# Causal attention cut to the visible columns, expert weights queued behind the scatters, and normalizations copied out by two engines

## What was changed

Five things. (1) A function of its own for the causal attention: 20 units written out instead of a loop over the blocks, each over the columns up to and including its own block (125, 250, 375, 500, 626), with as many transposes and value products; it writes its result instead of adding to a cleared one. The graph convolutions keep the old function. (2) `normalize` copies one half of the features with ScalarE and the other with VectorE, and the first four blocks are released before the fifth is turned. (3) In the three stages of experts only the first tile's weights are issued ahead of the wait for the scatter; those of tiles 1 and 2 follow behind the token loads of their tile. (4) In the first of these stages ScalarE waits for the scatter before it issues three other loads (`load_pairs`, 1375 KB each). (5) In the last stage the rows to be scattered stand in five buffers instead of two, lent by a tensor that is no longer in use there.

```diff
 # normalize
+                dve.wait_ge(turned, 1)
+                scale = 1.0 if weight is None else weight[:, 1:2]
+                v.tensor_scalar(xT[:, 1, 0:4 * NP], P[:, 2, 0:4 * NP], scale, None, ALU.mult)
+                dve.wait_ge(turned, 2)
+                v.tensor_scalar(xT[:, 1, 4 * NP:NODES], P[:, 3, 0:NP], scale, None, ALU.mult)
...
-                turn(k, pe, xn, 0, normed).then_inc(turned, 1)
+                for b in range(NB):
+                    pe.wait_ge(normed, b + 1)
...
+                    if b >= 3:
+                        last.then_inc(turned, 1)
...
                 act.wait_ge(turned, 1)
-                for m in range(KD):
-                    scale = 1.0 if weight is None else weight[:, m:m + 1]
-                    a.activation(xT[:, m, 0:4 * NP], P[:, 2 * m, 0:4 * NP], ACT.Copy, scale=scale)
-                    a.activation(xT[:, m, 4 * NP:NODES], P[:, 2 * m + 1, 0:NP], ACT.Copy, scale=scale)
+                a.activation(xT[:, 0, 0:4 * NP], P[:, 0, 0:4 * NP], ACT.Copy, scale=scale)
+                act.wait_ge(turned, 2)
+                a.activation(xT[:, 0, 4 * NP:NODES], P[:, 1, 0:NP], ACT.Copy, scale=scale)
 # moe0_tiles and moe2_tiles (moe3_tiles alike, with one load of weights a tile)
-                for t in range(RING):
-                    first(t)
-                    second(t)
+                first(0)
+                second(0)
                 sp.wait_ge(scattered, 16 * NB * TOP)
                 for t in range(RING):
                     tokens(t)
+                    if t:
+                        first(t)
+                        second(t)
 # moe0_tiles
             def _(act):
+                act.wait_ge(scattered, 16 * NB * TOP)
                 for c in range(12, 15):
                     load_pairs(k, nc.scalar, c)
 # causal_attention
+    UNITS = NB * H
+    width = lambda u: NC if u // H == NB - 1 else (u // H + 1) * NP
...
+                        t.matmul(P[0:NP, 2 * s, 0:width(u)], q, k.kT[:, h // 2, 0:width(u)], start=True, stop=False)
+                        m = t.matmul(P[0:NP, 2 * s, 0:width(u)], k.ident16[0:NP, 0:NP], neg[:, d, 0:width(u)],
+                                     start=False, stop=True)
...
+                    for j in range(d + 1):
+                        m = t.matmul(P[s * HD:(s + 1) * HD, 6 + s, 0:NP], k.v[:, j, vcols[u % H]:vcols[u % H] + HD],
+                                     wT[s][:, j, :], start=(j == 0), stop=(j == d))
...
+                    chain(vec.tensor_reduce(top[:, s, 0:1], given, AX.XY if u // H == NB - 1 else AX.X, ALU.max))
...
+                    vec.scalar_tensor_tensor(w[s][:, 0:n], e[s][:, 0:n], 1.0, times[:, d, 0:n], ALU.mult, ALU.mult,
+                                             accum_out=den[:, s, 0:1]).then_inc(weighed, 1)
...
 # moe2_attention
-        attention(k, "causal", k.qs, k.kT, k.v, [0, 0, 64, 64], k.oT_padded, neg, causal)
+        causal_attention(k, [0, 0, 64, 64], neg, causal)
 # moe3_tiles
-        hr = [k.sb(f"moe3_rows{s}", [NP, H]) for s in range(2)]
+        hr = [k.wconv[0:NP].rearrange("p i a n -> p (i a n)")[:, b * H:(b + 1) * H] for b in range(NB)]
...
-                    if b >= 2:
-                        act.wait_ge(scattered[b % 2], 16 * (b // 2))
                     for half in range(2):
-                        nc.scalar.activation(hr[b % 2][:, half * 512:(half + 1) * 512], P[0:NP, 2 * (b % 2) + half, :],
+                        nc.scalar.activation(hr[b][:, half * 512:(half + 1) * 512], P[0:NP, 2 * (b % 2) + half, :],
                                              ACT.Copy).then_inc(rows_ready, 1)
```

More of the change, by code:

```diff
@@ L576, in _ @@
                                         ALU.mult).then_inc(normed, 1)
+                dve.wait_ge(turned, 1)
[3 more added lines that the diff above has]
+                v.tensor_scalar(xT[:, 1, 4 * NP:NODES], P[:, 3, 0:NP], scale, None, ALU.mult)
             @block.tensor
             def _(pe):
-                turn(k, pe, xn, 0, normed).then_inc(turned, 1)
+                for b in range(NB):
+                    pe.wait_ge(normed, b + 1)
+                    for m in range(KD):
+                        last = nc.tensor.transpose(P[:, 2 * m + b // 4, (b % 4) * NP:(b % 4 + 1) * NP],
+                                                   xn[:, b, m * 128:(m + 1) * 128], k.const[0:NP, C_ID:C_ID + NP])
+                    if b >= 3:
+                        last.then_inc(turned, 1)
             @block.scalar
@@ L586, in _ @@
                 a.activation(rs[:, 1, :], rs[:, 0, :], ACT.Sqrt).then_inc(root, 1)
+                scale = 1.0 if weight is None else weight[:, 0:1]
                 act.wait_ge(turned, 1)
-                for m in range(KD):
-                    scale = 1.0 if weight is None else weight[:, m:m + 1]
-                    a.activation(xT[:, m, 0:4 * NP], P[:, 2 * m, 0:4 * NP], ACT.Copy, scale=scale)
-                    a.activation(xT[:, m, 4 * NP:NODES], P[:, 2 * m + 1, 0:NP], ACT.Copy, scale=scale)
+                a.activation(xT[:, 0, 0:4 * NP], P[:, 0, 0:4 * NP], ACT.Copy, scale=scale)
+                act.wait_ge(turned, 2)
+                a.activation(xT[:, 0, 4 * NP:NODES], P[:, 1, 0:NP], ACT.Copy, scale=scale)
     k.stack = k.all
@@ L1767, in rgcn, with causal_attention, scores, _ @@
     rgcn_layer(k, 1)
+def causal_attention(k, vcols, neg, times):
+    nc, P = k.nc, k.psum
+    H, HD = 4, 64
+    SC = HD ** -0.5
+    UNITS = NB * H
+    width = lambda u: NC if u // H == NB - 1 else (u // H + 1) * NP
+    with ExitStack() as st:
+        k.stack = st
+        top = k.sb("causal_top", [NP, 2, 2])
+        e = [k.sb(f"causal_exp{s}", [NP, NC]) for s in range(2)]
+        w = [k.sb(f"causal_weights{s}", [NP, NC]) for s in range(2)]
+        wT = [k.sb(f"causal_weightsT{s}", [NP, NB, NP]) for s in range(2)]
+        den = k.sb("causal_den", [NP, 2, 3])
+        top_ready, exped, weighed, divided, turned, wT_ready, step = (
+            k.sem(f"causal_{s}") for s in ("top_ready", "exped", "weighed", "divided", "turned", "wT_ready", "attn_step"))
+        scored, mixed, taken = ([k.sem(f"causal_{n}{s}") for s in range(2)] for n in ("scored", "mixed", "taken"))
+        def scores(u):
+            s = u % 2
+            if u // H == NB - 1:
+                return P[0:NP, 2 * s:2 * s + 2, 0:HC], lambda t: t[:, 0:NC].rearrange("p (a n) -> p a n", a=2)
+            return P[0:NP, 2 * s, 0:width(u)], lambda t: t[:, 0:width(u)]
+        with nc.Block() as block:
+            @block.tensor
+            def _(pe):
+                t = nc.tensor
+                def score(u):
+                    d, h, s = u // H, u % H, u % 2
+                    q = k.qs[:, s, h // 2, d * NP:(d + 1) * NP]
+                    if d == NB - 1:
+                        for half in range(2):
+                            at = slice(half * HC, (half + 1) * HC)
+                            t.matmul(P[0:NP, 2 * s + half, 0:HC], q, k.kT[:, h // 2, at], start=True, stop=False)
+                            m = t.matmul(P[0:NP, 2 * s + half, 0:HC], k.ident16[0:NP, 0:NP], neg[:, d, at], start=False,
+                                         stop=True)
+                    else:
+                        t.matmul(P[0:NP, 2 * s, 0:width(u)], q, k.kT[:, h // 2, 0:width(u)], start=True, stop=False)
+                        m = t.matmul(P[0:NP, 2 * s, 0:width(u)], k.ident16[0:NP, 0:NP], neg[:, d, 0:width(u)],
+                                     start=False, stop=True)
+                    m.then_inc(scored[s], 1)
+                def mix(u):
+                    d, s = u // H, u % 2
+                    pe.wait_ge(wT_ready, u + 1)
+                    if u >= 2:
+                        pe.wait_ge(taken[s], u // 2)
+                    for j in range(d + 1):
+                        m = t.matmul(P[s * HD:(s + 1) * HD, 6 + s, 0:NP], k.v[:, j, vcols[u % H]:vcols[u % H] + HD],
+                                     wT[s][:, j, :], start=(j == 0), stop=(j == d))
+                    m.then_inc(mixed[s], 1)
+                score(0)
+                score(1)
+                for u in range(UNITS):
+                    if u + 2 < UNITS:
+                        pe.wait_ge(exped, u + 1)
+                        score(u + 2)
+                    if u:
+                        mix(u - 1)
+                    pe.wait_ge(divided, u + 1)
+                    for j in range(u // H + 1):
+                        m = t.transpose(P[0:NP, 4 + j // 4, (j % 4) * NP:(j % 4 + 1) * NP],
+                                        w[u % 2][:, j * NP:(j + 1) * NP], k.const[0:NP, C_ID:C_ID + NP])
+                    m.then_inc(turned, 1)
+                mix(UNITS - 1)
+            @block.scalar
+            def _(act):
+                a = nc.scalar
+                def exps(u):
+                    act.wait_ge(top_ready, u + 1)
+                    given, part = scores(u)
+                    a.activation(part(e[u % 2]), given, ACT.Exp, bias=top[:, u % 2, 1:2], scale=SC).then_inc(exped, 1)
```

(56 more changed lines are left out.)

## The computation

```python
x = x + L0_gnn(layernorm(x), edge_index, ...)
x = x + L0_ffn(layernorm(x), ...)          # top-2 of 8 experts, 256 -> 1024 -> 256
...
x = x + L2_ffn(layernorm(x), ...)          # causal attention, then top-2 of 8 experts
...
x = x + L3_ffn(layernorm(x), ...)          # 256 -> 1024, then one of 8 experts, 1024 -> 256

# in L2_ffn: 4 heads of 64
scores = einsum('bhtd,bhsd->bhts', q, k) / sqrt(64)
scores = where(causal, scores, -1e30)
att = softmax(scores, axis=-1)
y = einsum('bhts,bhsd->bhtd', att, v)
```

## The kernel as it stood

| | before |
|---|---|
| median of 3 runs | 2031.52 us |
| profiled execution, its own time | 2029.77 us |
| profiled execution, span | 2027.9 us |
| granted TensorE clock, mean | 0.875 |
| busy: TensorE matmul | 1570.4 us (77%) |
| busy: VectorE | 1051.1 us (52%) |
| busy: ScalarE | 534.4 us (26%) |
| busy: GpSimd | 652.7 us (32%) |
| DMA, mean rate | 144 GB/s |

### Profiler output for the unedited kernel

How to read it: one execution, slowest core, us unless ns; L and a number is a source line. 1 busy time by engine, 2 the same in 40 slices (tenths; PEclk the granted TensorE clock), 3 DMA queues, 4 the chain that set the end, 5 groups by cost and what they waited for, 6 DMA issues and landing times. The chain is left out here.

```text
span 2027.9 us, 25969 instructions
## 1 busy us (share of the span) xinstructions
PE 1570.4 (77%) x7691; PEld 1185.3 (58%) x7692; DVE 1051.1 (52%) x2866; ACT 534.4 (26%) x1112; POOL 652.7 (32%) x463
## 2 busy tenths in 40 slices
PE   5777698989817965558999979719884899997465
PEld 3654475766617963335767757618772466666454
DVE  6999887878662323232322357612212588881111
ACT  3655233343302310200000003301100266652000
POOL 2544056576544454612000000020002477750001
PEclk8999798989858987779999979859986899998577
DMA  7940541313157964206585610046762466650365
GB/s 277 355 138 0 189 149 2 85 2 85 1 200 234 341 192 62 43 6 203 202 232 202 215 42 1 0 158 208 254 196 69 129 201 201 201 157 22 108 219 184
DMA packets 165282, 292.40 MB, mean 144 GB/s; under 512 B 82982, under 2 KB 121106, under 8 KB 154954
## 3 DMA queue, kind: packets, MB, share of 16 engines
q1 hardware_dynamic: 74842, 234.15, 33.9%
q0 software_dynamic: 89920, 52.89, 12.4%
q10 hardware_dynamic: 432, 4.22, 0.5%
HBM read 239.16 MB, written 51.63 MB: 143 GB/s over the span
## 5 line engine op out<-in xcount | busy, mean ns | idle before, releaser
L792 POOL DMA_INDIRECT cells<-cell_add,cell x165 | 333.2, 2020 | 337.6 <-DMA cells<-cell_add,cell 126.8
L1613 POOL DMA_INDIRECT edge_rows<-node_tables,e_srci x168 | 166.4, 991 | 99.2 <-issue 50.5
L1733 PE MATMUL psum<-rgcn_all_h,rgcn_cells 125*125 125x256 f32 x800 | 175.5, 381 | 9.0 <-DVE rgcn_cells L1690 9.0
L1733 PEld LDWEIGHTS psum<-rgcn_all_h,rgcn_cells 125*125 125x125 f32 x800 | 151.2, 189 | 35.6 <-issue 13.2
L1106 POOL DMA_INDIRECT sorted_tokens<-xn,slot x20 | 24.9, 1243 | 422.2 <-POOLq L1024 399.1
L635 PE MATMUL psum<-kT,q_halves 128*125 128x313 f32 x352 | 121.5, 433 | 3.5 <-PEq L804 2.3
L2282 DVE TENSOR_TENSOR edge_pre<-psum,edge_rows 128x512 f32<-128x512 f32 x168 | 112.4, 683 | 9.1 <-PE psum L2187 9.0
L1982 PE MATMUL psum<-moe_tokens,moe_first 128*114 128x128 f32 x816 | 100.0, 286 | 15.9 <-DMA moe_first<-in_moe_first 12.3
L519 PE MATMUL psum<-const,xn 125*128 125x125 f32 x100 | 24.0, 422 | 113.9 <-DVE xn L575 109.4
L1982 PEld LDWEIGHTS psum<-moe_tokens,moe_first 128*114 128x114 f32 x816 | 97.7, 190 | 20.9 <-DMA moe_first<-in_moe_first 17.4
L1115 POOL DMA_INDIRECT moe_back<-sorted_results,slot x15 | 18.4, 1227 | 275.7 <-DMA sorted_results<-moe_y 271.8
(11 more groups left out here) (454 smaller groups left out, 3311.9 us busy)
## 6 DMA issues: line engine op xcount, KB each, us to landing
cells<-zeros SPq DMA_DIRECT2D x2, 12500.0 KB, 60.9
rgcn_cells<-cells SPq DMA_DIRECT2D x40, 625.0 KB, 3.9
rgcn_more_cells<-cells SPq DMA_DIRECT2D x40, 625.0 KB, 5.1
moe_first<-in_moe_first SPq DMA_DIRECT2D x17, 1369.0 KB, 15.2
moe_first<-in_moe_first SPq DMA_DIRECT2D x17, 1030.0 KB, 8.6
pairs<-key_rows SPq DMA_DIRECT2D x12, 1375.0 KB, 10.6
moe_second<-in_moe_second SPq DMA_DIRECT2D x12, 1152.0 KB, 7.0
moe_wd<-in_moe_down SPq DMA_DIRECT2D x12, 1152.0 KB, 7.8
```

What stands on the lines that cost most here:

```text
L792: k.nc.gpsimd.indirect_dma_start(out=k.cells[n % 2], out_offset=bass.IndirectOffsetOnAxis(ap=k.cell[:, n:n + 1], axis=0), in_=k.cell_add[: ...
L1613: k.nc.gpsimd.indirect_dma_start(out=rows[:, :], out_offset=None, in_=table, in_offset=bass.IndirectOffsetOnAxis(ap=index[:, n:n + 1], axi ...
L1733: m = t.matmul(P[0:NP, 4 + b // 2, (b % 2) * D:(b % 2 + 1) * D], near[u % 4][0:NP, r * NODES + b * NP:r * NODES + (b + 1) * NP], ah[j % 2] ...
```

## On the chip

New time over old: 0.9732, so faster.

| | before | after |
|---|---|---|
| median of 3 runs | 2031.52 us | 1972.14 us (1968.97 to 1976.54) |
| ratio after / before | | 0.9732, 95% interval 0.9687 to 0.9778 |
| span of the profiled execution | 2027.9 us | 1974.7 us |
| granted TensorE clock, mean | 0.875 | 0.879 |
| busy: TensorE / VectorE / ScalarE | 1570.4 / 1051.1 / 534.4 us | 1548.9 / 1044.0 / 516.4 us |

What follows compares the result with a forecast made beforehand. Every stage lies on the path, so gains add: attention 15, normalizations 10, third block's experts 12, first block's 10, last stage 13, sum 60 us, giving 1971 us; 1950 to 1996 held 8 times in 10.

Steps and rivals of the forecast that it cites:

- Attention, 15 us forecast: Causal attention: units average 375 of 626 columns; 14 us from narrower work, 2 for clearing and extra unit, minus 1.
- 14 us on narrower work of VectorE: Causal attention: reduction, masked product and scaling lose 0.7 us a unit, 14 us over 20 units.
- the 1 us taken off for small units that wait for hand-overs: Causal attention: small units wait for hand-overs between engines, which costs 1 us of the gain.
- the 2 us for the clearing and the odd extra unit: Causal attention: dropping the clearing and the odd extra unit gives 2 us more.
- Normalizations, 10 us forecast: Twelve normalizations: copies shared by two engines and released a block early give about 0.9 us each, 10 us.
- Third block's experts, 12 us forecast: With one tile's weights ahead, the scatter lands sooner and TensorE starts 13 us earlier; gain 12 us.
- about 5 us: Third block's experts: time in which the scatter should land with only one tile's weights ahead.
- later weights arrive about as they are needed: Third block's experts: the weights issued later hardly delay their tiles, so 12 us of a 13 us earlier start stay.
- First block's experts, 10 us forecast: DMA is full before the first tile; tiles waiting for weights give back part of the earlier start; gain 10 us.
- Last stage, 13 us forecast: Five buffers end ScalarE's 12.45 us wait; tokens come some 18 us earlier, deferred weights take back 5; gain 13 us.
- the deferred weights take 5 us back: Last stage: weights moved behind the scatter cost 5 of the 18 us by which tokens come earlier.
- The way to end slower: Three expert stages: scatters land no sooner, late weights cost some 32 us against 25 saved, 2039 us; chance of slower 0.03.

Runs made afterwards that it cites:

- unchanged: Profiled executions, of the kernel before and of experiments, in which that stage's code is the one of before; third block's experts took 195.7 to 204.3 us there (four).

## Review

### Why the prediction was right, and where its terms were wrong

The forecast was 60 us faster, 1971 us; 1972.14 was measured. It added up five gains, each in a stage of its own on the path. That much was right: every stage became shorter, the third block's experts only by the mean of three executions that scatter widely. That the sum came out within 1 us is luck: the attention gave 8.7 us and the last stage some 2 us more than forecast, the first block's experts 7.4 us and the third block's some 3 us less.

The main cause of the outcome, the largest of the five, is the attention over the visible columns. Put into the kernel before by itself, it took 23.7 us out of its stage (114.3 to 90.6 us between two fixed marks), and the kernel took 1996.7 us instead of 2027.83. Written out in the same way but over all columns, the stage lost 5.4 us, so some 18 us of the 23.7 are the columns.

- **Attention, 15 us forecast, 23.7 measured: mis-sized.** The mechanism was right, and so was its main term: 14 us on narrower work of VectorE were forecast. Against the same code over all columns, the mean reduction became 0.27 us shorter, the masked product 0.26 and the scaling 0.13, which is 13.2 us over 20 units. The first term that failed is the 1 us taken off for small units that wait for hand-overs: TensorE's part shrinks with the columns too, and VectorE's wait for scores fell by 4.8 us (7.3 to 2.5 us in all) instead of growing. The second is the 2 us for the clearing and the odd extra unit, in place of which 5.4 were measured. Of these, 2.8 us lie ahead of the first score, where the two clearing writes took 1.4 us, and VectorE waited 1.4 us less for a value product that TensorE had made at a granted clock of 0.50 before and made at 1.00 now; the other 2.6 us lie at the two ends of the row of units. For VectorE's instructions the section on the trn2 errata in the Trainium skill, page "VectorE: DVE Perf Modes", gives (N + 151) / 0.96 ns for a float32 addition of two tensors; the reduction here comes near it, 281 ns measured against 288 at 125 columns and 800 to 809 against 809 at 626.
- **Normalizations, 10 us forecast, some 8 to 13 by estimate: in line, not shown alone.** Three gaps between square roots with little else in them became 0.9, 1.1 and 0.7 us shorter. Twelve of these make 8 to 13 us, an estimate from those three. A longer gap, of 74 us in both kernels, shows no gain, and no run had the shared copies alone.
- **Third block's experts, 12 us forecast, 9 measured with wide scatter.** TensorE started 15 us earlier, since the scatters landed in 4.9 us instead of 14.1; "about 5 us" was forecast. The forecast put the weights in the same queues as the scatters. In the trace the packets of the weights are in queue q1 and those of the scatters in q0, so what they share is the 16 DMA engines. The doubtful step is that later weights arrive about as they are needed. With the loads of the later tiles left out a tile took 7.8 us, with them 8.6 to 9.9 under either order, so the stage is paced by its weights. How much of the 15 us is paid back varied: the stage took 180.5, 192.3 and 200.9 us in three executions of one code, against 200.2 as the mean of unchanged. The price of the late weights in this stage stays open.
- **First block's experts, 10 us forecast, 2.6 measured: one wait missing.** The forecast had the weights give back a part of the earlier start, and they did: TensorE started 13.4 us earlier, the second tile then waited for its weights, and the last results were stored 7.8 us earlier. The step that failed is what it left out, the engine behind the store. GpSimd, which has to gather the results, was still at its adds for a later layer, and the gather moved by only 2.6 us. With five of these 32 adds moved to a later stage the gather followed the store again, and 7.1 us were gained in this stage.
- **Last stage, 13 us forecast, 15.2 measured.** Five buffers alone gave 10.7; with the order of the weights as well it was 15.2, and unchanged executions differ by up to 7.6. One step was wrong: the tokens did not come 18 us earlier. The last scatter went out 17.1 us earlier, but the tokens could be read only 11.5 us earlier, because the last of five scatters back to back needed 12.8 us from its issue to its landing. That the deferred weights take 5 us back does not show: from TensorE's start to the gather it took 66.9 us, and 66.7 to 73.9 in unchanged executions.
- **The way to end slower**, scatters paced by their own row writes so that they land no sooner, is refuted for the token scatters: 14.1 to 4.9 us. For the wider rows of the last stage it may hold in part: with only one tile's weights ahead the landing still took 12.8 us. The section on queues, rings and completion order of "DMA: Bandwidth & Descriptors" in the Trainium skill says that each DMA engine takes turns between the queues that have work, a packet at a time. The shorter landing with fewer weights in the other queue agrees; no run here shows the turns themselves.

### What to carry to other kernels

Skipping masked columns pays on every engine that walks them, so add up the wait between engines as well as the busiest engine's own share. Before loads are moved behind a transfer, ask which tile will miss them and whether the stage runs at the pace of those loads: a part of an early start is then only a loan (5.6 of 13.4 us in the first block). When one engine's stage ends earlier, look at what else stands in the queue of the engine that has to take over; here GpSimd's adds for a later layer kept 5 of 7.8 us.

### What the runs showed of the hardware that was not expected

TensorE's granted clock falls around the start of the causal units, and how far the fall reaches into them differs from kernel to kernel. In the kernel before it was 0.50, the lower of the levels of 2.4 and 1.2 GHz, from 1220 to 1222 us, ahead of the first score, and TensorE had been busy for 1.34 of the 4 us before that. From 1224 us on it was 1.00:

```profile
1216.00:1220.00 4.00, 1.34 (x7) 0.87 (x6) 2.43 (x3) 0.00 (x0) 0.00 (x0) 0.94 0.00 0
1220.00:1222.00 2.00, 2.00 (x12) 2.00 (x11) 0.00 (x0) 0.00 (x0) 0.00 (x0) 0.50 0.00 0
1224.00:1240.00 16.00, 15.52 (x92) 11.30 (x93) 13.59 (x37) 6.95 (x12) 0.00 (x0) 1.00 0.00 1
```

In the kernel after, TensorE had been busy for 2.60 of the 6.5 us ahead of the first score, and the clock was 0.50 from 1219 to 1229 us, inside the units of 125 and 250 columns. With the new attention alone put into the kernel before it was 0.50 from 1228 to 1237 us, again inside these units. Two other executions with the old units had it at 0.50 for 6 us that reached into the first units (in one of them 1227 to 1233 us), and there the first scaling came 6.9 to 7.0 us behind the first score instead of 5.25. Written out over all columns it did not fall at all (1.00 from 1220 to 1250 us). So the longest falls stand in the narrow units, but that narrowness causes them is not shown. The units of 125, 250, 375 and 500 columns took 1.8, 2.2, 2.4 and 2.7 us each in the kernel after; what the low clock adds to the first two was not separated.

In the third block's experts a long wait for weights can cost twice. A group of 48 up-projection matmuls takes 5.47 us at the full clock. Of the eleven groups of the kernel after that had waited for weights, the five with the longest waits (2.2 to 3.5 us) took 7.05 to 7.13 us, at a granted clock of 0.76 to 0.77. With only the order of the weights changed in the kernel before, one group stayed at 5.47 us after a wait of 2.84 us, so it does not follow every time.
